# A six-layer kernel: the last layer's rows added inside its block loop, and the softplus of a selective scan summed on TensorE

## The diff under test

In s1 the four terms of the softplus (`e`, `e1`, `du`, `delta`) are no longer added by GpSimd in three passes: TensorE adds them in PSUM with an identity matrix, four multiplications for each 512 columns, and ScalarE copies the sum back into `delta`. The term with Dskip becomes one more multiplication of TensorE, with a diagonal matrix, into the sum over the states; the multiplication by silu(z) moves from GpSimd to VectorE, into the pass that reads this sum. The slots of the other work are laid out anew: the rows of m2 are added and the statistics taken at the end of the sequence before (slots 28 to 31), ScalarE's turn of most work comes a slot behind TensorE's, and the Silu of u goes by halves.

In m3 the sorted table is divided into four segments of 16 tiles, each sorted by expert. Once the blocks of a segment are through, GpSimd fetches two rows-of-tiles after each further block's loads, VectorE adds them two blocks later, and SyncE stores x as it is done. What is left comes behind the last block. `add_and_store` and its barrier go. m0 to m2 keep one segment.

```diff
@@ moe, routing: segments
+                link(nc.vector.tensor_copy(size[:, 0, :], upto[:, 0, :]))
+                if S > 1:
+                    link(nc.vector.tensor_tensor(size[:, 1:S, :], upto[:, 1:S, :], upto[:, 0:S - 1, :], ALU.subtract))
+                link(nc.vector.tensor_tensor_scan(run_end[:, :, :].rearrange("p i e -> p (i e)"), c.ones_f[:, 0:S * E],
+                                                  size[:, :, :].rearrange("p i e -> p (i e)"), 0.0, ALU.mult, ALU.add))
+                link(nc.vector.tensor_tensor(offset[:, :, :], run_end[:, :, :], upto[:, :, :], ALU.subtract))
+                if S > 1:
+                    link(nc.vector.tensor_tensor(further[:, 1:S, :], offset[:, 1:S, :], offset[:, 0:S - 1, :], ALU.subtract))
...
+                for i in range(1, S):
+                    link(nc.vector.tensor_tensor(over[:, :, :], cum[:, :, :], over_tiles(upto[:, i - 1, :]), ALU.is_ge))
+                    link(nc.vector.tensor_tensor(shifted[i % 2][:, :, :], over[:, :, :], over_tiles(further[:, i, :]), ALU.mult))
+                    if i > 1:
+                        link(nc.vector.tensor_tensor(shifted[i % 2][:, :, :], shifted[0][:, :, :], shifted[1][:, :, :], ALU.add))
+                if S > 1:
+                    link(nc.vector.tensor_tensor(cum[:, :, :], cum[:, :, :], shifted[(S - 1) % 2][:, :, :], ALU.add))
...
+                link(nc.vector.tensor_tensor(passed[:, :, :], c.block_row[:, :].unsqueeze(2).to_broadcast([P, NBLK + 2, S * E]),
+                                             run_end[:, :, :].rearrange("p i e -> p (i e)").unsqueeze(1).to_broadcast([P, NBLK + 2, S * E]),
+                                             ALU.is_ge))
                 link(nc.vector.tensor_reduce(bmap[:, :], passed[:, :, :], AX.X, ALU.add))
+                for i in range(1, S):
+                    link(nc.vector.tensor_scalar(round_done[:, :], bmap[:, :], float(E), float(-E), ALU.is_ge, ALU.mult))
+                    link(nc.vector.tensor_tensor(bmap[:, :], bmap[:, :], round_done[:, :], ALU.add))
@@ moe, block loop: gathers, additions and stores of x inside
+            LEAD = 3
+            LAG_ADD = 2
+            RINGS = 8
+            full_at = [min((2 * P * end + E * (BLK - 1)) // BLK, NBLK) for end in ends]
+            turn_of, turns = {b: [] for b in range(NBLK)}, 0
+            for b in range(NBLK):
+                for _ in range(pace):
+                    part = next((i for i, end in enumerate(ends) if turns < 2 * end))
+                    if turns < 2 * add and b >= full_at[part] + LEAD:
+                        turn_of[b].append(divmod(turns, 2))
+                        turns += 1
+            late = [divmod(i, 2) for i in range(turns, 2 * add)]
...
+            def get_row(pool, t, k):
+                part = next(i for i, end in enumerate(ends) if t < end)
+                if k == 0 and (t == 0 or t in ends):
+                    for u in range(2):
+                        pool.wait_ge(y_stored[u], (full_at[part] + 1 - u) // 2 * 16)
+                wait(pool, mine_added, (t - RINGS) * 2 + k + 1)
+                pool.indirect_dma_start(mine[:, t % RINGS, k, :], None, c.rows_out[0:full_at[part] * BLK, :],
+                                        bass.IndirectOffsetOnAxis(get_i[k][:, t:t + 1], 0)).then_inc(mine_here[t % RINGS], 16)
+            def add_row(dve, t, k):
+                dve.wait_ge(mine_here[t % RINGS], (t // RINGS + 1) * 32)
+                if k == 1:
+                    dve.wait_ge(mine_added, t * 2 + 1)
+                nc.vector.scalar_tensor_tensor(
+                    out=c.x[:, at(t), :], in0=mine[:, t % RINGS, k, :].unsqueeze(1), scalar=weight[k][:, at(t)],
+                    in1=c.x[:, at(t), :], op0=ALU.mult, op1=ALU.add).then_inc(mine_added, 1)
+            def send_x(sp, g):
+                sp.wait_ge(mine_added, (g + 1) * 2 * GRP)
+                sp.dma_start(o_v[:, at(g, GRP), :], c.x[:, at(g, GRP), :]).then_inc(x_stored, 16)
...
+                    for t, k in turn_of[b]:
+                        get_row(pool, t, k)
+                for t, k in late:
+                    get_row(pool, t, k)
...
+                    for b in range(NBLK):
+                        step(b, b % 2, first=(b == 0), last=(b == NBLK - 1))
+                        for t, k in turn_of[b - LAG_ADD] if b >= LAG_ADD else ():
+                            add_row(dve, t, k)
@@ selective_scan, gpsimd
-            def soften(t, h, i):
-                done = t * 4 * HALVES + 4 * h
-                if i == 0:
-                    pool.wait_ge(soft_act, t * 6 + 6)
-                    nc.gpsimd.tensor_tensor(e[:, h, :], e[:, h, :], e1[:, h, :], ALU.subtract).then_inc(soft_pool, 1)
...
-            def gate(s, h):
-                pool.wait_ge(y_ready, s * HALVES + h + 1)
-                pool.wait_ge(z_ready, s + 1)
-                nc.gpsimd.tensor_tensor(y[:, h, :], y[:, h, :], z[:, h, :], ALU.mult).then_inc(y_gated, 1)
+            def delta_times_u(t, h):
+                pool.wait_ge(delta_ready, t * 4 + h * HC + HC)
+                pool.wait_ge(u_ready, (t + 1) * HALVES)
+                nc.gpsimd.tensor_tensor(du[t % 2][:, h, :], delta[t % 2][:, h, :], u[t % 2][:, h, :],
+                                        ALU.mult).then_inc(du_ready, 1)
...
+            GATHERS = [i for i in range(3, 30) if i not in (5, 8, 11, 14, 17, 20, 23, 26, 29)][0:2 * TILES]
             def slot(s, t, i):
-                if s >= 1 and i == 1:
-                    gate(s - 1, 1)
-                if 0 <= s < SEQS and i == 17:
-                    gate(s, 0)
+                if t is not None and i == 0:
+                    take_root(t)
+                if 0 <= s < SEQS and i == 5:
+                    delta_times_u(s, 1)
                 if t is not None and t + 1 < SEQS:
-                    if i == 4:
+                    if i == 1:
                         stage_index(t + 1)
-                    if 5 <= i < 5 + 2 * TILES:
-                        gather(t + 1, i - 5)
-                if t is not None and i == 7:
-                    take_root(t)
-                if 0 <= s < SEQS and i in (0, 2, 3):
-                    soften(s, 1, (0, 2, 3).index(i) + 1)
-                if t is not None and i >= ALLN - 5:
-                    for half, part in (((0, 0),), ((0, 1),), ((0, 2), (0, 3)), (), ((1, 0),))[i - (ALLN - 5)]:
-                        soften(t, half, part)
+                    if i in GATHERS:
+                        gather(t + 1, GATHERS.index(i))
+                if t is not None and i == ALLN - 3:
+                    delta_times_u(t, 0)
@@ selective_scan, tensor
-                    wait(pe, y_ready, q // NS)
+                    wait(pe, y_gated, q // NS)
+                    pe.wait_ge(u_ready, (q // ALLN + 1) * HALVES)
+                    for cc in range(HC):
+                        nc.tensor.matmul(y_ps[:, at(cc, 512)], skip[:, h, :], u[q // ALLN % 2][:, h, at(cc, 512)],
+                                         start=True, stop=False)
                 pe.wait_ge(prod_ready, q + 1)
                 for cc in range(HC):
                     ins = nc.tensor.matmul(y_ps[:, at(cc, 512)], c.ident[:, :], prod[q % 2][:, at(cc, 512)],
-                                           start=(n == 0), stop=(n == NS - 1))
+                                           start=False, stop=(n == NS - 1))
...
+            def soften(t, k):
+                use = Use("soft", t, k)
+                h, cc = k // HC, k % HC
+                pe.wait_ge(soft_act, t * 7 + 6 + h)
+                use.fill(pe)
+                terms = (e, e1, du[t % 2], delta[t % 2])
+                for part in range(4):
+                    ins = nc.tensor.matmul(use.ps[:, :], c.ident[:, :], terms[part][:, h, at(cc, 512)],
+                                           start=(part == 0), stop=(part == 3))
+                ins.then_inc(use.full, 1)
             def slot(s, t, i):
-                if s >= 1 and 4 <= i < 8:
-                    project_out(s - 1, (i - 4) // 2, (i - 4) % 2)
-                if 0 <= s < SEQS and 8 <= i < 10:
-                    for k in range(2 * (i - 8), 2 * (i - 8) + 2):
+                if 0 <= s < SEQS and i == 0:
+                    for k in (2, 3):
+                        soften(s, k)
...
+                if t is not None and i == 26:
+                    for k in (0, 1):
+                        soften(t, k)
@@ selective_scan, scalar
+            def rounded_part(t, h):
+                act.wait_ge(soft_act, t * 7 + 5)
+                nc.scalar.activation(e1[:, h, :], e1[:, h, :], ACT.Identity, scale=-1.0, bias=1.0).then_inc(soft_act, 1)
+            def softened(t, k):
+                use = Use("soft", t, k)
+                use.read(act)
+                nc.scalar.copy(delta[t % 2][:, k // HC, at(k % HC, 512)], use.ps[:, :]).then_inc(delta_ready, 1)
+                act.wait_ge(delta_ready, t * 4 + k + 1)
+                act.sem_inc(use.free, 1)
...
+                if s == -1 and i == 0:
```

(162 more changed lines are left out.)

166 lines of the change are left out of this document (52 added, 114 removed).

## The computation

```python
# s1: the selective scan, 256 channels, 16 states each
delta = softplus(delta + dt_proj_b)
def step(s, inp):
    d_t, u_t, B_t, C_t = inp
    dA = exp(d_t[..., None] * A)
    s = s * dA + (d_t * u_t)[..., None] * B_t[:, :, None, :]
    y_t = einsum('bhdn,bhn->bhd', s, C_t)
y = (ys + x * Dskip) * silu(z)
out = y @ out_proj_w.T

# m2, m3: top 2 of 8 experts, capacity 2561 rows each
k_probs, k_idx = top_k(softmax(xf @ router_w.T), 2)      # k_probs then normalised
keep = rank < capacity                                   # rank: position within the expert
h = silu(einsum('ech,ehf->ecf', buf, w1))
out_buf = einsum('ecf,efh->ech', h, w2)
combined = sum(out_buf[flat_e, slot] * keep * k_probs)   # over a token's two rows
x = x + 0.5 * (combined + xn)
```

## Baseline

| what | value |
| --- | --- |
| median of 3 runs | 3675.93 us (3675.07 to 3676.57) |
| the profiled execution's own time | 3672.71 us |
| its span | 3662.9 us |
| granted TensorE clock over the span | 0.874 |
| busy, share of the span | PE 74%, DVE 60%, ACT 42%, POOL 56% |
| 2150 to 2400 us, within the scan s1, busy | PE 184.85 us, DVE 227.27, ACT 140.10, POOL 223.42, clock 0.92 |
| 3300 to 3480 us, within the blocks of m3, busy | PE 180.00 us, DVE 57.30, ACT 70.45, POOL 88.62, clock 1.00 |
| longest wait of a scan of s1 for `dBu` | 65.9 us of 71.4 us, ahead of the first step |
| one VectorE pass over 128x512 float32 in the routing of m3 | 0.692 us |

### One profiled run, no edit

How to read it: one execution, slowest core, us unless ns; L and a number is a source line. 1 busy time by engine, 2 the same in 40 slices (tenths; PEclk the granted TensorE clock), 3 DMA queues, 4 the chain that set the end, 5 groups by cost and what they waited for, 6 DMA issues and landing times. The chain is left out here.

```text
span 3662.9 us, 45021 instructions
## 1 busy us (share of the span) xinstructions
PE 2695.6 (74%) x12336; PEld 1873.5 (51%) x12336; DVE 2196.0 (60%) x3918; ACT 1531.8 (42%) x2662; POOL 2052.9 (56%) x1665
## 2 busy tenths in 40 slices
PE   5788885999668888547995478777868765689900
PEld 4677774344557777546994123323323322579900
DVE  5655553566565555485331599898998988733312
ACT  4333333665433333234332565466456543533300
POOL 0466663222036666423454688988988775245466
PEclk9999997777589999859997799899899999699955
DMA  6011112010311111251222588778778875322222
GB/s 167 27 38 40 40 37 57 23 35 0 106 35 39 38 39 38 54 150 41 71 69 56 182 277 281 253 264 290 258 256 278 264 261 191 89 59 70 69 69 74
DMA packets 286348, 429.39 MB, mean 117 GB/s; under 512 B 58332, under 2 KB 195839, under 8 KB 286240
## 3 DMA queue, kind: packets, MB, share of 16 engines
q1 hardware_dynamic: 250784, 357.34, 30.0%
q0 software_dynamic: 35456, 70.86, 8.2%
HBM read 367.51 MB, written 62.39 MB: 117 GB/s over the span
## 5 line engine op out<-in xcount | busy, mean ns | idle before, releaser
L593 POOL DMA_INDIRECT m_rows<-rows_in,m_source x568 | 550.7, 969 | 698.0 <-SPq L547 222.5
L1490 PE MATMUL s_y_ps<-s_prod,ident 128*128 128x512 f32 x1024 | 552.3, 668 | 280.1 <-DVE s_prod L1759 280.0
L1752 DVE TENSOR_TENSOR_SCAN s_dA<-s_dA,s_dBu 128x1024 f32<-128x1024 f32 x256 | 586.2, 2290 | 145.1 <-POOL s_dBu L1450 71.4
L1450 POOL TENSOR_TENSOR s_dBu<-s_du,s_B_row 128x1024 f32<-128x1024 f32 x256 | 602.6, 2358 | 104.1 <-DVE s_dA L1752 92.6
L643 PE MATMUL m_Y_ps<-m_own,m_hid 128*128 128x128 f32 x4544 | 562.3, 277 | 45.1 <-DVE m_hid L733 39.2
L627 PE MATMUL m_A_ps<-m_rowsT,m_own 128*128 128x256 f32 x2272 | 570.4, 384 | 11.1 <-issue 4.4
L643 PEld LDWEIGHTS m_Y_ps<-m_own,m_hid 128*128 128x128 f32 x4544 | 530.9, 192 | 61.2 <-DVE m_hid L733 52.3
L1490 PEld LDWEIGHTS s_y_ps<-s_prod,ident 128*128 128x128 f32 x1024 | 192.8, 206 | 601.7 <-DVE s_prod L1759 405.7
L600 POOL DMA_INDIRECT rows_by_token<-m_y_sb,m_target x284 | 310.8, 1094 | 270.2 <-DVE m_y_sb L743 201.1
L627 PEld LDWEIGHTS m_A_ps<-m_rowsT,m_own 128*128 128x128 f32 x2272 | 413.5, 193 | 62.4 <-issue 10.0
L684 ACT ACTIVATE m_act_a<-m_A_ps,m_own 128x256 f32<-128x256 f32 x568 | 232.2, 471 | 475.7 <-PE m_A_ps L627 423.3
(11 more groups left out here) (228 smaller groups left out, 3644.7 us busy)
## 6 DMA issues: line engine op xcount, KB each, us to landing
s_B_row<-s_bc_rows SPq DMA_DIRECT2D x256, 512.0 KB
s_C_row<-s_bc_rows SPq DMA_DIRECT2D x256, 512.0 KB
rows_out<-m_y_sb SPq DMA_DIRECT2D x142, 128.0 KB
rows_in<-m_xs SPq DMA_DIRECT2D x64, 256.0 KB, 2.3
m_rows<-rows_in,m_source POOLq DMA_INDIRECT x568
s_got<-rows_by_token SPq DMA_DIRECT2D x16, 512.0 KB
m_got<-rows_by_token SPq DMA_DIRECT2D x32, 256.0 KB, 4.0
rows_by_token<-m_y_sb,m_target POOLq DMA_INDIRECT x284
```

Of the source, the lines that this page charges most:

```text
L593: pool.indirect_dma_start(rows[:, b % 2, r, :], None, c.rows_in, bass.IndirectOffsetOnAxis(source[:, 2 * b + r:2 * b + r + 1], 0)).then_in ...
L1450: nc.gpsimd.tensor_tensor(dBu[q % RING][:, :], du[s % 2][:, h, :], B_row[q % RING][:, :], ALU.mult).then_inc(dBu_ready, 1)
L1490: ins = nc.tensor.matmul(y_ps[:, at(cc, 512)], c.ident[:, :], prod[q % 2][:, at(cc, 512)], start=(n == 0), stop=(n == NS - 1))
L1752: nc.vector.tensor_tensor_scan(dA[q % 2][:, :], dA[q % 2][:, :], dBu[q % RING][:, :], 0.0, ALU.mult, ALU.add).then_inc(scanned, 1)
```

## Expected

VectorE's chain of passes was taken to set the scan's pace. From 3676 us, 40 came off for the scan and 62 for m3's blocks and end, and 13 were added for routing: 3587 us, 3550 to 3625 in 8 cases of 10.

## Measured

About level: a run takes 0.46% more time than it did.

The kernel got slower. The median is 3693.03 us over 8 runs (3686.82 to 3699.28), against 3675.50 us (3673.76 to 3679.31) for the kernel before beside it; the ratio is 1.0046, 95% interval 1.0035 to 1.0057. The profiled execution took 3693.22 us, 20.5 us more than the one of before. Its span is 3691.4 us, 28.5 us more than before: the recorded span falls short of the execution's own time by 9.8 us before and by 1.8 us after, and what lies in these differences the traces don't show.

What follows compares the result with a forecast made beforehand.

Steps and rivals of the forecast that it cites:

- The scan was to win 40 us: Scan of s1: the change ends 40 of the 73 us that VectorE waits for `dA` and x.
- The first half of the argument: Scan: relieving GpSimd and spreading ScalarE's bursts cuts VectorE's 73 us of waits for `dA` and x, taken as 40 us.
- idles 275.7 us waiting for products: Scan: TensorE's 160 added multiplications, 107 us at 669 ns, cost nothing, as it idles 275.7 us waiting for products.
- The blocks of the last layer were to lose 57 us: Blocks of m3: two more gathers in each of 45 blocks cost 1.27 us a block, 57 us.
- with four gathers a block takes 5.0 us: Blocks of m3: GpSimd's gathers follow each other by 1.25 us, so four make a block 5.0 us instead of 3.73.
- The end was to take 60 us: End of m3: some 12 us of waiting for the last stored blocks plus 38 gathers at 1.25 us, before 179 us.
- The routing was to lose 13 us: Routing of m3: 9 passes at 0.69 us and some 7 us of smaller and longer ones, 13 us lost.
- The case for slower: Scan: TensorE's added 107 us hold back products, none of the 40 us returns, 3734 us; slower by over 0.2%: 0.04.

## Afterwards

### Why the prediction was wrong

The forecast was 3587 us (3550 to 3625), 89 us faster; measured are 3693 us, 18 us slower. The profiled spans place nearly all of the 106 us between them in two terms, 58 us in the scan and 64 in the blocks of the last layer. The last layer won nothing, as its blocks lost 121 us and its end won 122, and the scan lost 18 us, because TensorE's work now holds back the sums that VectorE waits for.

**The scan was to win 40 us, and lost 18.** It makes the difference between level and slower: with the scan of before put back, and the last layer left as changed, the kernel is level with the one before (ratio 1.0004, against 1.0046 and 1.0054 for the changed kernel, each beside the kernel before on its own chip). The first half of the argument came true. VectorE's waits for `dA` and for the additions to x, 73 us, are all gone. The step that failed put no cost on the 160 added multiplications of TensorE because it "idles 275.7 us waiting for products". TensorE does its work in order, and VectorE's product of a step needs the sum of the product two steps earlier. What counts is how long TensorE is away from these sums at one time. In slot 26 of every sequence it waits 2.4 us for ScalarE, then does the softplus sums of one half, eight multiplications that come 0.86 us apart, 6.9 us, and then the sum of a product at 1.7 us; a step of VectorE has 3.5 us. VectorE stood 4.2 us there, once 5.7. The trace (start, us, instruction, idle before it and its releaser):

```profile
2563.93 1.98 PE L1577 MATMUL s_y_ps<-s_prod,ident 128*128 128x512 f32 x4 [1.48 <-DVE s_prod L1886]
2568.31 1.99 PE L1643 MATMUL s_bank<-s_e,ident 128*128 128x512 f32 x4 [2.40 <-ACT s_e L1772]
...
2574.43 1.02 PE L1643 MATMUL s_bank<-s_delta,ident 128*128 128x512 f32 x2
2575.28 4.03 PE L1577 MATMUL s_y_ps<-s_prod,ident 128*128 128x512 f32 x9
2577.30 1.22 DVE L1886 TENSOR_TENSOR s_prod<-s_dA,s_C_row 128x1024 f32<-128x1024 f32 x1 [4.22 <-PE s_y_ps L1577]
```

With three of the four terms left out, the wait behind this slot fell from 34.7 us to 2.3 us over the stage, and the stage by 22 us, to 1026.8; over five traces with all four terms it took 1043.8 to 1055.5 us, and 1030.4 before the change. So the added work did land on the path, a step at a time, although TensorE is idle for 185 us of the changed stage. The added work was priced at 107 us, and TensorE's busy time in the stage rose by 112 us (754.8 to 867.1), but this is luck: the mean of 669 ns belongs to one of two overlapping records for each multiplication of 512 float32 columns, and back to back such a multiplication takes 0.86 us at full clock. The same run shows that the softplus sums are not the whole: without three of their terms VectorE still waits 90 us for TensorE, and the stage wins 4 us on the one before and not 40. The waits behind two more slots, 18 us each, go with TensorE's waits, in its own order, for ScalarE's Silu and copies. Another 22 us stand ahead of the gates between the halves, 3.2 us in each of seven sequences: up to there TensorE has a convolution beside the sum in each of eight slots, 3.4 us of the 3.5, and having come late into them it stays one sum late. For these waits the cause is read from the trace; no run tests it.

**The blocks of the last layer were to lose 57 us, and lost 121.** The four gathers of a block do follow each other by 1.25 us, and GpSimd's own pace was taken rightly. The step that failed is "with four gathers a block takes 5.0 us": it took GpSimd's pace for the only cost of saturating it. Each of the 45 blocks took 3.73 + 121 / 45 = 6.4 us. While GpSimd had six or eight indirect DMAs in one unbroken run, TensorE's signals to the other engines did not come through, and then came 0.06 us apart, 1 to 2 us after the run. ScalarE and VectorE stood up to 9.5 us at a time, TensorE behind them, and its clock fell. That the gathers are the cause is shown from both sides: with the same rows' worth fetched by plain loads of SyncE the blocks took 276.5 us and the kernel 0.9653 of the time before; with the gathers alone, and no addition or store of x among the blocks, they took 395.8 us. With one gather after a block the loss was half of this (blocks of 331.5 us), and every run of six was held. That the late signals are how the gathers cost the time rests on the semaphore records; how the one unit holds the other's signals is not shown.

**The end was to take 60 us and took 52.** Before it took 174, not 179: the 19 us between the last block and the first gather were counted from GpSimd's last load, and only 4.8 of them lie behind the last product. So 122 us were saved there where 119 were forecast, and this term was right; 38 gathers were left, as counted. The 122 us won here are what the 121 us lost in the blocks ate up.

**The routing was to lose 13 us and lost 8.1.** The nine passes at 0.69 us are there, and two that took 0.8 us take 2.6 us. With the scan of before put back the same stretch took 11.8 us more than before, so how much of it shows depends on what stands ahead of it.

The case for slower was that TensorE's added 107 us in the scan hold back the products, 3734 us. It named the right engine, and priced it by its added work, where the waits tell: VectorE's idle time ahead of its products and gates rose from 9 to 119 us, against 79 us of other waits that went within the stage. What was set against it, TensorE's idle time, is the failed step itself.

### What to carry to other kernels

The idle share of an engine does not say that work can be put on it: if it works in order between two steps of the chain, compare the longest stretch that one slot gives it, its waits for others included, with the time the chain leaves. Spreading such a block over slots in pieces shorter than that is what this suggests; it was not tried here. Before work is moved onto GpSimd's queue of indirect DMAs, count how long its unbroken runs become: a queue that was idle a third of the time with two DMAs in a row is another thing than one with six or eight, and if the trace shows several engines starting together after a pause of it, or releasers that it can't name, lay the semaphore records beside the instructions.

### What the runs showed of the hardware

- In long unbroken runs of GpSimd's indirect DMAs TensorE's semaphore changes are recorded over 6 us after the ends of its instructions (3399.42 and 3405.66 in the changed kernel), in bursts some 0.06 us apart. Runs of eight ended so in 54 of 55 cases in the first and third layer of the kernel before, and in 10 of 10 in the last layer of the changed one; over the last layers of all traces it is 48 of 53, over the first and third 407 of 450. With one gather a block, runs of six ended so in 12 of 12 cases and runs of three in 0 of 16; runs of two did in 1 of 66 in the last layer before. The runs of six that open the first and third layers, where TensorE starts some 4 us into the run, were followed by none. The ends of TensorE's instructions are modelled, so a stall in the array could be mistaken for a late signal in one case; but signals of work that ends over 1.95 us and that come within 0.16 us can't be the array's own pace. Whether the release comes of GpSimd falling idle or of its last DMA landing was not tried. SyncE's plain DMAs of the same size show nothing of it.
- The record of a gather tells nothing of its data: one pair of gathers whose records end at 3463.5 and 3464.7 us landed at 3464.8 and 3466.2 us. The Trainium skill, in "Perfetto Trace Analysis", section "DMA Instruction — SWDGE (GPSIMD)", says that the profiler's end for such a DMA is the end of writing its descriptors and not of moving the data, and this trace agrees, with 1.3 to 1.5 us between them.
- TensorE's clock stood at 2.4 GHz through the blocks of m3 before, but for the first 10 us. In the changed kernel it fell to 1.2 GHz 15 times in the blocks, after such stalls, for 82 us in all, and sixteen records of the second product took 3.78 us in it, against 1.95 at full clock. The Trainium skill, in "TensorE: Matmul & The Clock Gate", Part 1, says that activity releases the clock and idling lowers it; the trace agrees. With SyncE's loads it did not fall in the 180 us shown above (1.00).
